# Splitting the last group of an SSD-plus-MoE block and reordering its emission lists

### Which function is being tuned?

```
x = u
x = x + layernorm(ssd(layernorm(x)))      # in-projection, causal conv of 4 taps, SiLU,
                                          # chunked state scan with 4 heads, gated RMS norm, out-projection
x = x + layernorm(ffn(layernorm(x)))
ffn(x): scores = sigmoid(x @ gate_W); take the best 2 of 8 experts, weights normalised
        y = sum_e gate[e] * (gelu(x @ W1[e] + b1[e]) @ W2[e] + b2[e])
        return y + gelu(x @ Ws1 + bs1) @ Ws2 + bs2          # hidden width 64 each
layernorm(x) = (x - mean) / sqrt(var + 1e-5)
```

### Which lines change?

Two separate things are changed. First, the last group (15) has its four tiles in two banks: tiles 0 and 1 in sx_bank, tiles 2 and 3 in tail_bank. VectorE reads the statistics of each half as it is done, and does the Newton steps itself; then ScalarE and GpSimd finish tiles 0 and 1, VectorE finishes tiles 2 and 3, and each half has a store of its own. Second, LAST and PAIR have another order. In LAST, `('first', 1, 0, 0)` comes after tail step 7, where it came after 12; `('reduce', 2, 0, 0)`, `('weigh', 2, 0, 0)`, `('output', 0, 0, 0)`, `('first', 1, 0, 1)` and `('second', 0, 1, 3)` are new in it, and `('compare', 3, 0, 0)` and `('gates_out', 1, 0, 0)` are left to PAIR. In PAIR `('second', -1, 1, 0)` stands behind one `first` where it stood behind two.

```diff
+        def second_tile(g, t):
+            bank = tail_bank if g == NM - 1 and t >= MT // 2 else second_in(g)
+            return bank[:, t * D:(t + 1) * D]
...
         LAST = [
-            ('square', 1),
-            ('chunk', 0), ('route', 0), ('exp', 4), ('compare', 0, 0, 0), ('state', 0),
-            ('chunk', 1), ('exp', 5), ('exp', 6), ('keep', 0, 0, 0), ('outproj', 1),
...
-            ('gates_out', 1, 0, 0), ('tail', 8), ('second', 0, 1, 1), ('tail', 9), ('second', 0, 1, 2),
-            ('compare', 2, 0, 0), ('tail', 10), ('tail', 11), ('tail', 12), ('first', 1, 0, 0), ('tail', 13),
-            ('compare', 3, 0, 0), ('keep', 2, 0, 0), ('route', 1),
+            ('chunk', 0), ('route', 0), ('compare', 0, 0, 0), ('keep', 0, 0, 0), ('exp', 4),
+            ('chunk', 1), ('reduce', 0, 0, 0), ('square', 1), ('outproj', 1), ('exp', 5), ('exp', 6), ('state', 0),
...
+            ('tail', 7), ('first', 1, 0, 0), ('tail', 8), ('tail', 9), ('gated', 0, 1, 3), ('apply', 0, 0, 0),
+            ('second', 0, 1, 0), ('second', 0, 1, 1), ('tail', 10), ('second', 0, 1, 2), ('tail', 11), ('tail', 12),
+            ('compare', 2, 0, 0), ('tail', 13), ('keep', 2, 0, 0), ('reduce', 2, 0, 0), ('weigh', 2, 0, 0),
+            ('route', 1), ('output', 0, 0, 0), ('first', 1, 0, 1), ('second', 0, 1, 3),
...
         PAIR = [
-            ('first', 0, 0, 1), ('second', -1, 1, 0), ('reduce', 1), ('store', -2, 1),
+            ('first', 0, 0, 0), ('second', -1, 1, 0), ('newton', -1, 0), ('weigh', 1),
...
+                if g == NM - 1:
+                    for a, ready in ((1, "end_out"), (0, "ob_done")):
+                        sp.wait_ge(S[ready], 1 if a else g + 1)
+                        sp.dma_start(out_v[:, g * MT + a * MT // 2:g * MT + (a + 1) * MT // 2, :],
+                                     outb[q][:, a * MT // 2:(a + 1) * MT // 2, :]).then_inc(stored[q], 16)
...
+            def apply_end(g, q):                                  # ScalarE
+                act.wait_ge(S["end_newton"], SHIFTED)
+                act.wait_ge(S["ob_done"], g - 1)
+                for t in range(MT // 2):
+                    n = q * MT + t
+                    nc.scalar.activation(onf[q][:, t, :], second_tile(g, t), ACT.Identity,
+                                         scale=ln["rst"][:, n:n + 1], bias=ln["shift"][:, n:n + 1]).then_inc(S["onf_done"], 1)
...
+                if g == NM - 1:                                   # GpSimd, output
+                    for t in range(MT // 2):
+                        pool.wait_ge(S["onf_done"], g + 1 + t)
+                        last = nc.gpsimd.tensor_tensor(outb[q][:, t, :], onf[q][:, t, :], x_all[:, g * MT + t, :], ALU.add)
+                    last.then_inc(S["ob_done"], 1)
...
+            def end_norm(g, q):                                   # VectorE
+                for part in range(2):
+                    tiles = range(part * MT // 2, (part + 1) * MT // 2)
+                    dve.wait_ge(S["half_out"], part + 1)
+                    for t in tiles:
+                        last = nc.vector.bn_stats(st6[:, q * MT + t, :], second_tile(g, t))
+                    link(last)
+                    for t in tiles:
+                        last = nc.vector.bn_aggr(mv[:, q * MT + t, :], st6[:, q * MT + t, :])
+                    link(last)
...
+            def end_newton(q):
+                for n in range(3):
+                    new = ln["rst"][:, cols] if n == 2 else nt_y[:, cols]
+                    link(nc.vector.tensor_tensor(sq_y, y, y, ALU.mult))
+                    link(nc.vector.tensor_tensor(half_y, sq_y, ln["mhalf"][:, cols], ALU.mult))
+                    link(nc.vector.tensor_scalar(sq_y, half_y, 1.5, None, ALU.add))
+                    link(nc.vector.tensor_tensor(new, sq_y, y, ALU.mult))
+                    y = nt_y[:, cols]
+                link(nc.vector.tensor_tensor(ln["shift"][:, cols], ln["nmean"][:, cols], ln["rst"][:, cols], ALU.mult))
+
+            def end_output(g, q):
+                for t in range(MT // 2, MT):
+                    n = q * MT + t
+                    last = nc.vector.tensor_scalar(onf[q][:, t, :], second_tile(g, t), ln["nmean"][:, n:n + 1],
+                                                   ln["rst"][:, n:n + 1], ALU.add, ALU.mult)
+                last.then_inc(S["end_normed"], 1)
+                dve.wait_ge(S["end_normed"], 1)
+                a = slice(MT // 2, MT)
+                nc.vector.tensor_tensor(outb[q][:, a, :], onf[q][:, a, :], x_all[:, g * MT + MT // 2:(g + 1) * MT, :], ALU.add
+                                        ).then_inc(S["end_out"], 1)
```

More of the change, by code:

```diff
@@ L191, in ssd_moe_block @@
             tr_done xft_done lg_done lg_read route route_exp compared kept weighed gtt_done gt_done gd_out f1_done
-            gelu_done hg_done fout_done fout_chain fout_newton onf_done ob_done""".split()
+            gelu_done hg_done fout_done fout_chain fout_newton onf_done ob_done
+            half_out end_chain end_newton end_normed end_out""".split()
         S = {n: sem(n) for n in names}
@@ L266, in ssd_moe_block @@
-            ('tail', 7), ('gated', 0, 1, 3), ('apply', 0, 0, 0), ('turn', 1, 0, 0), ('second', 0, 1, 0),
-            ('gates_out', 1, 0, 0), ('tail', 8), ('second', 0, 1, 1), ('tail', 9), ('second', 0, 1, 2),
-            ('compare', 2, 0, 0), ('tail', 10), ('tail', 11), ('tail', 12), ('first', 1, 0, 0), ('tail', 13),
-            ('compare', 3, 0, 0), ('keep', 2, 0, 0), ('route', 1),
+            ('chunk', 0), ('route', 0), ('compare', 0, 0, 0), ('keep', 0, 0, 0), ('exp', 4),
+            ('chunk', 1), ('reduce', 0, 0, 0), ('square', 1), ('outproj', 1), ('exp', 5), ('exp', 6), ('state', 0),
@@ new lines, in ssd_moe_block @@
+            ('sum', 1),
+            ('chunk', 2), ('exp', 7), ('ms', 1), ('chain', 1), ('first', 0, 0, 0), ('state', 1), ('newton', 1),
+            ('weigh', 0, 0, 0), ('turn', 0, 0, 0), ('apply', 1),
+            ('chunk', 3), ('gates_out', 0, 0, 0), ('gates', 0, 0, 0), ('state', 2), ('first', 0, 0, 1), ('state', 3),
+            ('back', 0), ('x1', 1),
+            ('chunk', 4), ('compare', 1, 0, 0), ('gate', 0), ('first', 0, 0, 2), ('square', 0), ('logits', 0),
+            ('gated', 0, 0, 0), ('gated', 0, 0, 1), ('first', 0, 0, 3), ('state', 4), ('keep', 1, 0, 0),
@@ new lines, in ssd_moe_block @@
+            ('shares', 0, 0, 0),
+            ('chunk', 5), ('first', 0, 0, 4), ('sum', 0), ('outproj', 0), ('ms', 0), ('gated', 0, 0, 2),
+            ('gated', 0, 0, 3), ('chain', 0), ('gates', 0, 1, 0),
+            ('chunk', 6), ('newton', 0), ('second', 0, 0, 0), ('shares', 0, 1, 0), ('state', 5), ('second', 0, 0, 1),
+            ('chunk', 7), ('second', 0, 0, 2), ('first', 0, 1, 0), ('state', 6), ('second', 0, 0, 3), ('apply', 0),
+            ('stats', 0, 0, 0), ('x1', 0), ('first', 0, 1, 1), ('back', 1), ('state', 7), ('gate', 1),
@@ new lines, in ssd_moe_block @@
+            ('first', 0, 1, 2), ('logits', 1), ('tail', 0), ('tail', 1), ('gated', 0, 1, 0), ('reduce', 1, 0, 0),
+            ('tail', 2), ('tail', 3), ('first', 0, 1, 3), ('gated', 0, 1, 1), ('newton', 0, 0, 0), ('tail', 4),
+            ('first', 0, 1, 4), ('gated', 0, 1, 2), ('weigh', 1, 0, 0), ('tail', 5), ('turn', 1, 0, 0), ('tail', 6),
+            ('tail', 7), ('first', 1, 0, 0), ('tail', 8), ('tail', 9), ('gated', 0, 1, 3), ('apply', 0, 0, 0),
+            ('second', 0, 1, 0), ('second', 0, 1, 1), ('tail', 10), ('second', 0, 1, 2), ('tail', 11), ('tail', 12),
@@ L270, in ssd_moe_block @@
+            ('compare', 2, 0, 0), ('tail', 13), ('keep', 2, 0, 0), ('reduce', 2, 0, 0), ('weigh', 2, 0, 0),
+            ('route', 1), ('output', 0, 0, 0), ('first', 1, 0, 1), ('second', 0, 1, 3),
         ]
         PAIR = [
-            ('stats', -1, 0), ('newton', -1, 0),
-            ('first', 0, 0, 0),
-            ('first', 0, 0, 1), ('second', -1, 1, 0), ('reduce', 1), ('store', -2, 1),
-            ('first', 0, 0, 2), ('second', -1, 1, 1), ('second', -1, 1, 2), ('apply', -1, 0), ('gates', 0, 1),
@@ L277, in ssd_moe_block @@
[L277 to L282, removed]
@@ L283, in ssd_moe_block @@
-            ('first', 0, 1, 3), ('second', 0, 0, 1), ('gated', 0, 1, 2),
-            ('first', 0, 1, 4), ('apply', -1, 1), ('shares', 1, 0), ('output', -1, 1), ('second', 0, 0, 2),
-            ('second', 0, 0, 3), ('gated', 0, 1, 3),
+            ('stats', -1, 0), ('reduce', 1),
+            ('first', 0, 0, 0), ('second', -1, 1, 0), ('newton', -1, 0), ('weigh', 1),
+            ('first', 0, 0, 1), ('store', -2, 1),
+            ('first', 0, 0, 2), ('second', -1, 1, 1),
+            ('first', 0, 0, 3), ('second', -1, 1, 2), ('gates', 0, 1), ('shares', 0, 0), ('apply', -1, 0),
@@ new lines, in ssd_moe_block @@
+            ('gated', 0, 0, 0), ('shares', 0, 1),
+            ('first', 0, 0, 4), ('turn', 1), ('gated', 0, 0, 1), ('gated', 0, 0, 2), ('output', -1, 0),
+            ('gated', 0, 0, 3),
```

(80 more changed lines are left out.)

### What did one profiled run look like?

The page is one execution under the profiler, slowest core; times in us unless marked ns, Lnnn a source line. Parts: engine busy times, 40 slices in busy tenths (PEclk is TensorE's granted clock), DMA queues, the critical chain, the costliest instruction groups (busy, mean ns, idle before and its releaser), DMA issues.

```text
span 625.4 us, 10820 instructions
## 1 busy us (share of the span) xinstructions
PE 521.3 (83%) x3390; PEld 354.5 (57%) x3390; DVE 445.1 (71%) x1295; ACT 385.9 (62%) x611; POOL 348.6 (56%) x811
## 2 busy tenths in 40 slices
PE   0877368888898898898898898878986899999991
PEld 0566124655665665665565565555755577777671
DVE  5682517877977977977977977976873777777651
ACT  0874545866966966966966967963233566555651
POOL 5852014556665765765756756746767155555444
PEclk9997669999999999999999999997996899999997
DMA  9400000000000000000000000002304457665531
GB/s 252 109 2 7 15 4 3 0 20 4 18 18 3 18 19 4 18 18 3 19 20 3 17 19 3 19 18 64 94 17 102 111 137 171 155 167 152 139 82 49
DMA packets 35955, 32.69 MB, mean 52 GB/s; under 512 B 7115, under 2 KB 25340, under 8 KB 35899
## 3 DMA queue, kind: packets, MB, share of 16 engines
q1 hardware_dynamic: 34651, 31.53, 20.1%
q10 hardware_dynamic: 1248, 0.48, 0.3%
HBM read 23.05 MB, written 4.65 MB: 44 GB/s over the span
## 4 chain that ended last, share of the span: by engine, by line
PE 37%; DVE 22%; POOL 17%; issue 12%; ACT 10%; DMA 2%; SPq 1%; POOLq 0%; ACTq 0%; DVEq 0%
DVE xbc L954 9%; PE proj L1259 8%; PE proj L1205 7%; PE ys_bank L1284 4%; PE sx_bank L1284 4%; PE ys_bank L1187 3%; DVE st L855 3%; POOL xn_tile L767 3%; POOL LE L741 3%; DVE LE L942 2%; ACT LE L556 2%; DVE Xdt L935 2%; ACT L556 1%; POOL Sd L713 1%; POOL pn_b L790 1%
## 5 line engine op out<-in xcount | busy, mean ns | idle before, releaser
L954 DVE SCALAR_TENSOR_TENSOR xbc<-proj,cw,xbc 128x1021 f32<-128x1021 f32 (+2 forms) x90 | 115.1, 1279 | 12.8 <-ACT xbc L567 11.5
L748 POOL TENSOR_TENSOR Xw<-Xdt,dec_all 128x256 f32<-128x256 f32 x56 | 34.4, 614 | 129.4 <-DVE Xdt L935 129.4
L1205 PE MATMUL proj<-xT_all,w_in 128*128 128x512 f32 x180 | 92.8, 640 | 15.9 <-DVE xbc L954 15.2
L556 ACT ACTIVATE LE<-exp_bank 128x1024 f32<-128x1024 f32 x64 | 65.5, 1024 | 22.2 <-PE exp_bank L1158 22.0
L1259 PE MATMUL proj<-xT_all,w 128*128 128x512 f32 x128 | 68.1, 634 | 4.3 <-ACT exp_bank L630 4.3
L741 POOL TENSOR_TENSOR LE<-LE,xbc 128x512 f32<-128x512 f32 x56 | 71.3, 1273 | 0.0
L630 ACT ACTIVATE exp_bank<-proj,b 128x512 f32<-128x512 f32 x64 | 41.8, 664 | 41.5 <-PE proj L1259 37.1
L567 ACT ACTIVATE xbc<-proj,cb,cw 128x1024 f32<-128x1024 f32 x30 | 36.2, 1205 | 38.4 <-PE proj L1205 38.4
L1205 PEld LDWEIGHTS proj<-xT_all,w_in 128*128 128x128 f32 x180 | 32.8, 199 | 45.9 <-issue 24.8
L1187 PE MATMUL ys_bank<-LE,Xdt 128*64 128x128 f32 x512 | 52.2, 288 | 1.0 <-POOL LE L741 0.7
L962 DVE TENSOR_TENSOR St<-ys_bank,Sd 128x256 f32<-128x256 f32 x48 | 20.2, 422 | 42.2 <-PE ys_bank L1187 35.1
(11 more groups left out here) (186 smaller groups left out, 1294.5 us busy)
## 6 DMA issues: line engine op xcount, KB each, us to landing
zs<-gates SPq DMA_DIRECT2D x16, 512.0 KB, 6.1
LE<-gates SPq DMA_DIRECT2D x16, 512.0 KB, 6.8
x_all<-in_u SPq DMA_DIRECT2D x16, 256.0 KB, 5.7
x_all<-on SPq DMA_DIRECT2D x16, 256.0 KB, 2.3
out_dram<-LE SPq DMA_DIRECT2D x16, 256.0 KB, 2.4
csl<-cs_rows SPq DMA_DIRECT2D x48, 4.0 KB
w<-in_W SPq DMA_DIRECT2D x2, 256.0 KB
w_in<-in_in_proj_w ACTq DMA_DIRECT2D x1, 386.0 KB, 4.4
```

What stands on the lines that cost most here:

```text
L556: nc.scalar.activation(LE[:, k % TPS, :, :], exp_bank[:, :, :], ACT.Exp).then_inc(S["exp_done"], 1)
L954: nc.vector.scalar_tensor_tensor(y, seq_cols[pair_of(s, JOBS.index(c))][:, 0:SEQ - late], cw[:, c, i:i + 1], y, ALU.mult, ALU.add).then_in ...
L1205: last = mm(seq_pair[pair_of(s, k)][:, m, :], w_in[:, col:col + P], xT_all[:, at:at + MW], start=True, stop=True)
```

### How fast was the old version?

| | before |
|---|---|
| median of 3 runs | 629.76 us |
| profiled execution | 627.34 us |
| its span | 625.4 us |
| PE busy | 521.3 us (83%) |
| DVE busy | 445.1 us (71%) |
| ACT busy | 385.9 us (62%) |
| POOL busy | 348.6 us (56%) |
| share of the chain that ended last | PE 37%, DVE 22%, POOL 17%, issue 12%, ACT 10% |

### Faster or slower?

The kernel now needs 1.5% less time.

| | before | changed |
|---|---|---|
| median | 629.75 us (6 runs, 628.45 to 635.1) | 620.65 us (6 runs, 619.45 to 622.1) |
| ratio to before | 1 | 0.9845, 95% interval 0.9809 to 0.9881 |
| profiled execution, its span | 627.34 us, 625.4 us | 621.33 us, 619.1 us |

What follows compares the result with a forecast made beforehand. The prediction took the last group's own chain to bound the end and a full TensorE to bound 490 to 608, with gaps before. It summed 629.8 - 4.5 (end) - 2.0 (lists) = 623.3 us, range 618.5 to 627.5.

Steps and rivals of the forecast that it cites:

- both terms: The end of the last group, 4.5 us in the sum, and the last scan's lists, 2.0 us.
- That the two parts add up: The change acts at the end and in the last scan, and the two gains, 4.5 and 2.0 us, add.
- The end gives 4.3 to 4.6 us: Last group's chain: early statistics, root on VectorE, shared output; the end moves by 4.6 us, 4.3 to 4.6 remain.
- The lists give 2 us, all of it work moved into TensorE's gap ahead of 490: Last scan: one expert product (1.0 us), one output tile (1.1 us) and an earlier shared product; 2 us taken.
- The expert product that was to move as well: Last scan: one expert product of 1.0 us that the new list takes into TensorE's gap ahead of 490.
- looked at only as a risk: Last scan: squares and statistics now stand behind the routing's compare, keep and reduce; TensorE might wait 3 us there.
- From 490 on TensorE is full, so that only moved work counts: From 490 to 608 TensorE is full; only work moved ahead of 490 shortens the time.
- The order inside the pairs moves nothing: PAIR's new order gives no gain while TensorE stays full.
- The way to the slower side: TensorE waits some 1 us in each of seven pairs and 3 us in the scan: 635 us; slower by over 1%: 0.05.

Runs made afterwards that it cites:

- the new head and the old tail: Kernel before with LAST in the new order up to chunk 5, the old order after it, old PAIR and old end: 627.03 us, ratio 0.9931.
- surplus products: Kernel before, with five products of one output tile computed again into unused tail_bank while TensorE waits for GELU: 630.51 us, ratio 0.9996.
- another run with the old lists and no surplus: Kernel before with the split last group alone, old LAST and PAIR: 627.26 us, ratio 0.9942.

### Why the time fell within the range although both terms were off

The kernel went from 629.75 to 620.65 us, by 9.8 us if the ratio 0.9845 is taken. The main cause is the new order of LAST, the list of the last scan: with both new lists and the old end the kernel took 624.38 us (ratio 0.9891, 6.9 us less; 4.7 to 5.2 us less by stretches of the traces), and with the new LAST and the old PAIR 624.62 us (0.9894). The smaller part is the split last group: alone it gave 627.26 us (0.9942, 3.7 us less). The forecast of 623.3 us, 6.5 us less, had the right direction and held the time in its range, but it gave the larger share to the end. That it came so near is in part luck: the end was taken 1.0 us too large and the lists some 3 to 5 us too small, and the two errors cancel in part.

- **That the two parts add up.** Right: 6.9 and 3.7 us alone, 9.8 together.
- **The end gives 4.3 to 4.6 us.** The mechanism was right: half of the statistics are read early, the thirteen small steps follow each other every 0.2 us on VectorE instead of every 0.28 on GpSimd behind another residual, and two engines share the rest. Its size was too large: the time from the last matmul's end to the end of the span fell from 13.10 to 9.62 us, by 3.5. The missing 1.0 us is the excess of one Newton step of 128x4 elements that took 1.13 us instead of 0.16, while GpSimd added the residual of group 14 (1.26 us). With that add cut to 4 columns (the rest of group 14's residual is left out) the step took 0.16 us and the end 8.62 us. Smaller misses nearly cancel: from the start of scale and shift to the last residual's end 1.66 us passed where 1.3 were taken, and from there to the end of the span 2.6 instead of 2.8. The Trainium skill says in "SBUF — State Buffer", section "SBUF: two separate sides", that a VectorE operation with two inputs in SBUF and a GpSimd operation that reads SBUF exclude each other, and that "the other fully blocks". The trace agrees: the step began 0.15 us behind the add and ended with it (613.40 and 613.38 us).
- **The lists give 2 us, all of it work moved into TensorE's gap ahead of 490.** This is the step that failed, by its size and by its reason. Between the traces before and after, the lists gave 2.56 us between chunk 0 and chunk 7 of the last scan (1.8 to 3.4 over all the traces with the old and with the new lists), 1.03 us from there to the first GELU behind the table load, and 2.64 us from there to the last matmul. Only one output tile of this was work moved into the gap: 10 matmuls (726 instead of 736 behind that GELU, 176 instead of 166 ahead of it), 1.2 us of busy time. The expert product that was to move as well does not show in these counts. The head of the list was looked at only as a risk; with the new head and the old tail the kernel took 627.03 us (ratio 0.9931), and chunk 7 came 38.07 us behind chunk 0 instead of 40.62 to 41.4. Which step of the head does it was not taken apart.
- **From 490 on TensorE is full, so that only moved work counts.** Not quite: the busy share hid some 1.2 us. Behind the table load VectorE did 3.4 us of routing sums ahead of the gate product, ScalarE's GELU waited 3.24 us, and TensorE either waited 1.18 us for it or, in the profiled execution before, ran at half of its clock for part of that time and looked busy: in the first 6 us after TensorE went on behind the table load the same 21 matmuls were 6.00 us busy at a granted clock of 0.72 and 4.82 us at 1.00. With the sums ahead of the scores, and one tile moved, the stretch is 121.16 us instead of 123.5 to 123.8. At the same clock and with the old PAIR the new LAST took 1.14 us of idle time and 1.23 us of work out of it. That the sums are what held the GELU is read from the traces; no run moved them alone.
- **The order inside the pairs moves nothing.** Right: 121.15 us with the old PAIR, 121.16 with the new.
- **The way to the slower side,** stalls of 1 us in each pair and 3 us in the scan, did not happen: no stretch got longer.

A later explanation fell too. The slow clock behind the 2.06 us wait looked like 1.5 us of the gain. But the old kernel with surplus products in that wait took 630.51 us (ratio 0.9996) although its clock stayed at 1.00 there. In another run with the old lists and no surplus the clock did not fall either, and the time up to the last matmul was 123.52 against 123.80 us. So the slow clock cost 0.3 us; what made it fall is not shown.

### What carries over to other kernels?

A stretch with TensorE at 10.00 of 10 us busy may still hide a wait: matmuls at half of the clock fill it. Before a stretch is called full, look at the granted clock and at what the neighbours wait for there. Put small routing or norm work where its engine is idle anyway (here beside a table load), not between a producer and the product that frees its buffers. Compare two traces by stretches between the same events, not by their spans, when the time ahead of the change differs from run to run.

### What did the runs show of the hardware?

- A VectorE tensor_tensor of 4 columns took 1.13 and 1.11 us instead of 0.16 when it met a GpSimd tensor_tensor of 512 columns that had begun 0.15 or 0.16 us earlier; beside one of 4 columns it took 0.16 us. A chain of small steps moved from GpSimd to VectorE is still not free of GpSimd.
- The same instructions run at another granted clock in another execution. Between 30 and 40 us, where all kernels here have the same code, the trace of the kernel before and that of the old lists with the new end show (PE busy, granted clock, DMA share, GB/s):

```profile
30.00:40.00 10.00, 9.66 (x66) 1.00 0.01 2
```

```profile
30.00:40.00 10.00, 9.50 (x47) 0.66 0.01 2
```

  The level of 2.4 GHz was granted throughout in the first, and 1.2 GHz for a part of the second; the last scan began at 411.26 and at 416.13 us. In the eight traces it began at 411.26 us with a mean granted clock of 0.96 up to there, at 413.54 to 414.67 us with 0.95 (four traces), and at 416.13 to 416.42 us with 0.94 (three). The runs of the kernel before lie between 628.3 and 635.9 us, and an effect of 1 us is read from stretches of the trace rather than from medians.
- A table load took 1.28 us, and the first activation with the new table followed within 0.02 us of its end: in the changed kernel the exponential's load stands from 485.40, the exponential from 486.70, the GELU's load from 487.02 and the GELU from 488.32. The Trainium skill, "ScalarE: Activation LUTs", section "What ACT_TABLE_LOAD costs", states about 1283 ns for the load, which the trace agrees with, and a drain of about 1380 ns besides, 2.66 us in all. The trace differs on the drain: a change of function cost 1.3 us here (485.39, the end of the copy before, to 486.70), and the measurement decides.
